# More attention blocks beside the weight jobs, and the two halves of each head exchanged by DMA

### What is the reference?

```python
xn = _layernorm(x)
q = xn @ Wq.T + bq; k = xn @ Wk.T + bk; v = xn @ Wv.T + bv      # 16 heads of 64
q = q * cos + _rotate_half(q) * sin                             # the same for k
# _rotate_half(x) = concatenate([-x[..., 32:], x[..., :32]])
s = softmax(q @ k.T / 8) @ v @ Wo.T + bo
# feed-forward part, every act_qdq with one scale for the whole tensor
xq = act_qdq(xn)
up = act_qdq(xq @ lpbq_dequant(w_up).T)
gate = act_qdq(xq @ lpbq_dequant(w_gate).T)
gate = act_qdq(gate * fixed_qdq_u16(sigmoid(gate)))
o = act_qdq(gate * up)
x = x + s * silu(o @ lpbq_dequant(w_down).T)
```

### Which lines change?

`MIX` goes from 11 to 13, so the same jobs are spread over 13 blocks, and the three passes have 19 blocks instead of 21. The matmuls with `rotm` go; instead four DMAs per unit copy `kb` to `ks` in SBUF with the groups of 32 partitions exchanged in twos, and the sine table carries the sign. Loads and tables of the opening are in another order: the identity alone is waited for, `wvT` comes in four pieces, and four of the plain sums move to VectorE. The stores around the softmax bound move, VectorE takes `out_copy` of a block after the first tile of the next one, and the order of the output pass and of the last loads changes. `wo_sb` and `ogr` change places.

```diff
-LNB = [(0, 1), (1, 2), (2, 4)] + [(i, i + 4) for i in range(4, NT, 4)]
+LNB = [(0, 2), (2, 4), (4, 6), (6, 8)] + [(i, i + 4) for i in range(8, NT, 4)]
-MIX = 11
+MIX = 13
-GATE = spread(MIX, [4, 8, 8, 8, 8, 8, 4])
-PROD = spread(MIX + 6, [2, 6, 6, 6, 6, 6, 6, 6, 4])
-OUT = spread(MIX + 14, [4, 12, 12, 12, 8])
+GATE = spread(MIX, [3, 9, 9, 9, 9, 9])
+PROD = spread(MIX + 6, [4, 6, 6, 6, 6, 6, 6, 6, 2])
+OUT = spread(MIX + 14, [6, 12, 12, 12, 4])
...
-        for u in range(NU):
-            kind, tg, p2 = units[u]
-            sp.wait_ge(S_("rope_add"), u + 1)
-            sp.dma_start((k_scr, q_scr)[kind][2 * p2:2 * p2 + 2, :, tg * 512:(tg + 1) * 512]
-                         .rearrange("h p t -> p h t"), ko[u % 3]).then_inc(S_(f"k_out{u % 3}"), 16)
+        sp.dma_start(bias_bc, bo.broadcast_to((128, D))).then_inc(S_("bo_in"), 16)
+        def shift_halves(u):
+            sp.wait_ge(S_("kb_made"), 2 * (u + 1))
+            if u >= 3:
+                sp.wait_ge(S_("rope_add"), u - 2)
+            for r in range(4):
+                sp.dma_start(ks[u % 3][32 * r:32 * r + 32, :, :],
+                             kb[u % 3][32 * (r ^ 1):32 * (r ^ 1) + 32, :, :]) \
+                    .then_inc(S_(f"k_shift{u % 3}"), 16)
+
+        for u in range(NU + 2):
+            if u < NU:
+                shift_halves(u)
+            if u >= 2:
+                kind, tg, p2 = units[u - 2]
+                sp.wait_ge(S_("rope_add"), u - 1)
+                sp.dma_start((k_scr, q_scr)[kind][2 * p2:2 * p2 + 2, :, tg * 512:(tg + 1) * 512]
+                             .rearrange("h p t -> p h t"), ko[(u - 2) % 3]) \
+                    .then_inc(S_(f"k_out{(u - 2) % 3}"), 16)
...
-        store_gu(2)
-        store_gu(3)
+        for n in range(2, 8):
+            store_gu(n)
         sp.wait_ge(S_("bound_dve"), 5)
...
-        for ci in range(MIX, NBLK):
-            if ci % NQ == 0 and ci // NQ + 1 < PAIRS:
-                sp.wait_ge(S_("pv_done"), ci)
+        for ci in range(MIX, NBLK + 1):
+            if ci > MIX and ci % NQ == 1 and ci // NQ + 1 < PAIRS:
+                sp.wait_ge(S_("pv_done"), ci - 1)
                 load_pair(ci // NQ + 1)
...
+                if t == NI + 4:
+                    for k in range(4):
+                        sp.wait_ge(S_(f"o_out{k}"), 16 * NI // 4)
+                    sp.wait_ge(S_("pv_done"), NBLK - NQ)
+                    load_group(0)
...
+        sp.wait_ge(S_("pv_done"), NBLK)
+        sp.dma_start(wo_sb, woT.rearrange("(c p) e -> p c e", p=128)).then_inc(S_("wo_in"), 16)
         for k in range(4):
             sp.wait_ge(S_(f"o_out{k}"), 16 * NP // 4)
-        load_group(0)
-        sp.wait_ge(S_("pv_done"), NBLK - NQ)
-        sp.dma_start(wo_sb, woT.rearrange("(c p) e -> p c e", p=128)).then_inc(S_("wo_in"), 16)
+        load_group(1)
...
-        pool.wait_ge(S_("x_in3"), 16)
-        pool.dma_start(wvT, wqkvT[:, 2 * D:3 * D].rearrange("(c p) e -> p c e", p=128)) \
-            .then_inc(S_("wv_in"), 16)
+        pool.wait_ge(S_("x_in0"), 16)
+        for k in range(4):
+            pool.dma_start(wvT[:, 2 * k:2 * k + 2, :],
+                           wqkvT[k * 256:(k + 1) * 256, 2 * D:3 * D].rearrange("(c p) e -> p c e", p=128)) \
+                .then_inc(S_(f"wv_in{k}"), 16)
...
-        pe.wait_ge(S_("consts_in"), 96)
+        pe.wait_ge(S_("ident_in"), 16)
...
-        def rotate(u):
-            pe.wait_ge(S_("kb_made"), 2 * (u + 1))
-            if u >= 1:
-                pe.wait_ge(S_("rope_sin"), u)
-            pe.matmul(P3[:, 0:512], rotm, kb[u % 3][:, 0, :], start=True, stop=True)
-            pe.matmul(P3[:, 512:1024], rotm, kb[u % 3][:, 1, :], start=True, stop=True) \
-                .then_inc(S_("rot_pe"), 1)
...
         def rope_sin(u):
             kind, tg, p2 = units[u]
-            dve.wait_ge(S_("rot_pe"), u + 1)
-            dve.tensor_tensor(ks[u % 2], P3.rearrange("p (h t) -> p h t", h=2),
+            dve.wait_ge(S_(f"k_shift{u % 3}"), 64 * (u // 3 + 1))
+            dve.tensor_tensor(ks[u % 3], ks[u % 3],
                               stab[:, tg * 512:(tg + 1) * 512].unsqueeze(1).broadcast_to((128, 2, 512)),
                               ALU.mult).then_inc(S_("rope_sin"), 1)
...
-        for ci in range(MIX, NBLK):
+        for ci in range(MIX, NBLK + 1):
...
-            for k in range(max(2, len(work))):
+            if ci == NBLK:
+                out_copy(NBLK - 1)
+            for k in range(max(4, len(work))):
+                if k == 0 and MIX < ci < NBLK:
+                    out_copy(ci - 1)
...
-            out_copy(ci)
-        norm_rcp(NBLK - 1)
```

More of the change, by code:

```diff
@@ L41, with lag @@
 START = 3
-MIX = 11
+MIX = 13
+def lag(i):
+    return 2 if i < 4 else 3 if i < 10 else 4 if i < 16 else 5 if i < 22 else 6
 def spread(first, counts):
@@ L50, in spread @@
         t += n
-    assert t == NP
+    at_[NBLK] = range(t, NP)
     return at_
-GATE = spread(MIX, [4, 8, 8, 8, 8, 8, 4])
-PROD = spread(MIX + 6, [2, 6, 6, 6, 6, 6, 6, 6, 4])
-OUT = spread(MIX + 14, [4, 12, 12, 12, 8])
+GATE = spread(MIX, [3, 9, 9, 9, 9, 9])
+PROD = spread(MIX + 6, [4, 6, 6, 6, 6, 6, 6, 6, 2])
+OUT = spread(MIX + 14, [6, 12, 12, 12, 4])
 def build_core():
@@ L90, in build_core @@
     rcp_scr = scr("rcp_scr", [2, 128, 8], F32)
[L93 to L97, removed]
     selm = np.zeros((128, 30), np.float32)
@@ L101, in build_core @@
     identc = nc.inline_tensor(np.eye(128, dtype=BF), "c_ident").ap()
-    rotc = nc.inline_tensor(rot.astype(BF), "c_rot").ap()
     selc = nc.inline_tensor(selm.astype(BF), "c_sel").ap()
@@ L106, in build_core @@
     ident = sb("ident", [128, 128], BF16)
-    rotm = sb("rotm", [128, 128], BF16)
     sel = sb("sel", [128, 32], BF16)
     bqk_sb = sb("bqk_sb", [128, 16], F32)
-    bv_bc = sb("bv_bc", [128, D], BF16)
-    bo_bc = sb("bo_bc", [128, D], BF16)
+    bias_bc = sb("bias_bc", [128, D], BF16)
     stat = sb("stat", [128, 7 * NT], F32)
@@ L127, in build_core @@
     srow = [sb(f"srow{i}", [128, 8], F32) for i in range(2)]
-    Z0, Z1, Z2, Z3, Z4 = 65536, 32768, 49152, 32768, 22528
+    Z0, Z1, Z2, Z3, Z4 = 65536, 32768, 49152, 34816, 22528
     ZT = Z0 + Z1 + Z2 + Z3 + Z4
@@ L148, in build_core @@
     kc = [at(f"kc{i}", [128, 2, 512], BF16, o3 + 6144 + i * 2048) for i in range(2)]
[L149 to L153, removed]
+    ks = [at(f"ks{i}", [128, 2, 512], BF16, o3 + 10240 + i * 2048) for i in range(3)]
+    ko = [at(f"ko{i}", [128, 2, 512], BF16, o3 + 16384 + i * 2048) for i in range(3)]
+    sq = [at(f"sq{i}", [128, 2, 512], BF16, o3 + 22528 + i * 2048) for i in range(3)]
+    xqb = at("xqb", [128, 1024], BF16, o3 + 28672)
+    xqf = at("xqf", [128, 1024], F32, o3 + 30720)
     x_q = at("x_q", [128, ND, TOK], BF16, o1)
@@ L159, in build_core @@
     eb = [at(f"eb{i}", [128, 512], F32, o3 + i * 2048) for i in range(6)]
-    wT = [at(f"wT{i}", [128, ND, 128], BF16, o3 + 26624 + i * 2048) for i in range(3)]
+    wT = [at(f"wT{i}", [128, ND, 128], BF16, o3 + 28672 + i * 2048) for i in range(3)]
     rbc_m = [at(f"rbc_m{i}", [128, QB], F32, o3 + 12288 + i * 2048) for i in range(2)]
@@ L179, in build_core @@
     obf = [at(f"obf{i}", [128, PW], BF16, o3 + 16384 + i * 2048) for i in range(4)]
[L180 to L183, removed]
+    ogr = [at("ogr0", [128, NI, 512], BF16, o0), at("ogr1", [128, NI, 512], BF16, o3)]
+    wo_sb = at("wo_sb", [128, ND, D], BF16, o0 + 24576)
+    s_sb = [at(f"s_sb{i}", [128, D], BF16, o0 + 40960 + i * 2048) for i in range(2)]
+    xres = [at(f"xres{i}", [128, D], BF16, o0 + 45056 + i * 2048) for i in range(2)]
     gsl = [at(f"gsl{i}", [128, D], F32, o0 + 49152 + i * 4096) for i in range(2)]
@@ L190, in build_core, with job_bank @@
     out_banks = lambda ci: P2 if ci < MIX else (P2, P3)[ci % 2]
+    def job_bank(i):
+        return P3[:, (i % 2) * 512:(i % 2 + 1) * 512]
     sEb = [sE[:, 32 * i:32 * i + 32] for i in range(4)]
@@ L290, in store_v @@
                 .then_inc(S_(f"v_out{i % 2}"), 16)
[L292 to L295, removed]
+        load_x(0)
+        load_x(1)
+        sp.dma_start(ident, identc).then_inc(S_("ident_in"), 16)
+        load_x(2)
+        load_x(3)
+        for dst, src in ((bias_bc, bv.broadcast_to((128, D))), (sel[:, 0:30], selc),
+                         (bqk_sb, bqk)):
             sp.dma_start(dst, src).then_inc(S_("consts_in"), 16)
@@ L341, in sp_program @@
         sp.dma_start(scal[0:1, 32:48], red_scr[8:9, 0:16]).then_inc(S_("bsum_in"), 16)
-        store_gu(2)
-        store_gu(3)
+        for n in range(2, 8):
+            store_gu(n)
         sp.wait_ge(S_("bound_dve"), 5)
         sp.dma_start(red_scr[9:10, 0:8], scal[0:1, 56:64]).then_inc(S_("bound_out"), 16)
-        store_gu(4)
-        store_gu(5)
+        store_gu(8)
         sp.wait_ge(S_("bound_out"), 16)
@@ L351, in sp_program @@
         load_pair(1)
-        for n in range(6, 4 * NUG):
+        for n in range(9, 4 * NUG):
             i = job_no["A", n]
@@ L369, in sp_program @@
```

(129 more changed lines are left out.)

### What did one profiled run look like?

How to read it: one execution, slowest core, us unless ns; L and a number is a source line. 1 busy time by engine, 2 the same in 40 slices (tenths; PEclk the granted TensorE clock), 3 DMA queues, 4 the chain that set the end, 5 groups by cost and what they waited for, 6 DMA issues and landing times.

```text
span 2029.1 us, 27833 instructions; the slowest of 8 cores (2010.5 to 2029.1 us)
## 1 busy us (share of the span) xinstructions
PE 1868.8 (92%) x8960; PEld 674.8 (33%) x8960; DVE 1221.9 (60%) x1533; ACT 1488.0 (73%) x1669; POOL 229.6 (11%) x317
## 2 busy tenths in 40 slices
PE   4999999889999999999997777789999988899998
PEld 2544333333333333333332111122222222234443
DVE  3874977576666566666646888867676644302223
ACT  6853444468788888888889999999999999950000
POOL 0000000001111111111101111112111111220000
PEclk9999999999999999999999999999999999999999
DMA  6973112464444644464426666779999799932231
GB/s 160 235 175 94 58 61 79 143 205 131 145 125 127 198 142 143 130 178 141 132 88 207 244 214 213 265 238 283 318 316 321 237 276 269 294 96 81 99 117 68
DMA packets 169167, 357.13 MB, mean 176 GB/s; under 512 B 51012, under 2 KB 75588, under 8 KB 166980
## 3 DMA queue, kind: packets, MB, share of 16 engines
q1 hardware_dynamic: 150132, 300.56, 45.8%
q0 software_dynamic: 18896, 54.81, 10.4%
HBM read 208.24 MB, written 146.93 MB: 175 GB/s over the span
## 4 chain that ended last, share of the span: by engine, by line
PE 58%; DMA 19%; ACT 16%; DVE 5%; issue 1%; SPq 0%; DVEq 0%; ACTq 0%; POOLq 0%
PE P L638 15%; ACT pt L820 13%; DMA t_scr<-gtmp 10%; PE P L589 8%; PE P L710 8%; PE P L689 6%; PE P L655 6%; DMA gin<-t_scr 5%; PE P L567 4%; PE P L691 4%; PE P L727 3%; ACT gtmp L828 2%; DVE gtmp L1147 2%; PE P L632 2%; PE P L610 1%
## 5 line engine op out<-in xcount | busy, mean ns | idle before, releaser
L820 ACT ACTIVATE pt<-P,scbc 128x1024 bf16<-128x1024 f32 x1024 | 1076.3, 1292 | 8.3 <-PE P L657 8.3
L655 PE MATMUL P<-ktq 64*128 64x512 bf16 x1024 | 387.5, 379 | 104.2 <-ACT pt L820 58.5
L689 PE MATMUL P<-pt,vpair 128*128 128x512 bf16 x1024 | 400.4, 391 | 9.0 <-DVE ev L1074 8.5
L657 PE MATMUL P<-ktq 64*128 64x512 bf16 x1024 | 396.7, 388 | 0.0
L691 PE MATMUL P<-pt,vpair 128*128 128x512 bf16 x1024 | 389.8, 381 | 0.0
L638 PE MATMUL P<-x_q,wT 128*128 128x512 bf16 x1536 | 366.2, 382 | 1.6 <-ACT eb L799 1.1
L655 PEld LDWEIGHTS P<-ktq 64*128 64x128 bf16 x1024 | 94.5, 92 | 545.7 <-issue 539.0
L1043 DVE TENSOR_REDUCE amx<-eb 128x1 f32<-128x512 f32 x192 | 129.7, 682 | 211.0 <-ACT eb L799 211.0
L799 ACT ACTIVATE eb<-P 128x512 f32<-128x512 f32 x192 | 114.6, 597 | 146.3 <-PE P L638 132.9
L638 PEld LDWEIGHTS P<-x_q,wT 128*128 128x128 bf16 x1536 | 150.6, 99 | 186.6 <-issue 10.9
L689 PEld LDWEIGHTS P<-pt,vpair 128*128 128x128 bf16 x1024 | 98.1, 96 | 241.8 <-issue 241.1
(11 more groups left out here) (107 smaller groups left out, 1926.9 us busy)
## 6 DMA issues: line engine op xcount, KB each, us to landing
gin<-t_scr SPq DMA_DIRECT2D x96, 512.0 KB, 9.8
up_scr<-eb SPq DMA_DIRECT2D x96, 256.0 KB, 3.2
gate_scr<-eb SPq DMA_DIRECT2D x96, 256.0 KB, 2.8
gin<-gate_scr SPq DMA_DIRECT2D x48, 512.0 KB, 4.6
t_scr<-gout SPq DMA_DIRECT2D x48, 512.0 KB, 3.0
gout<-up_scr SPq DMA_DIRECT2D x48, 512.0 KB, 12.1
t_scr<-gtmp SPq DMA_DIRECT2D x48, 512.0 KB, 9.2
v_scr<-vst SPq DMA_DIRECT2D x32, 384.0 KB, 5.2
```

The lines of the kernel that those rows point to most:

```text
L655: pe.matmul(sc[:, 0:QB], b[0:64, j * 128:(j + 1) * 128], b[0:64, q0:q0 + QB], start=True, stop=True, tile_position=(0, 0))
L657: pe.matmul(sc[:, QB:2 * QB], b[64:128, j * 128:(j + 1) * 128], b[64:128, q0:q0 + QB], start=True, stop=True, tile_position=(64, 0)).then_ ...
L689: pe.matmul(acc[:, 0:QB], vb[:, j, 0:128], pt[j % 4][:, 0:QB], start=(j == 0), stop=(j == NK - 1))
L820: act.activation(pt[j % 4], (P0, P1)[j % 2], AF.Exp, bias=scbc[:, 8 + pp:9 + pp], scale=0.125)._wait_ge(S_("score_pe"), g + 1) \
```

### How long did it take before?

| | us |
|---|---|
| time, median of 3 runs | 2087.59 (2028.64 to 2225.88) |
| time of the profiled execution | 2030.32 |
| its span, slowest core | 2029.1 |
| PE busy | 1868.8 (92%) |
| ACT busy | 1488.0 (73%) |
| DVE busy | 1221.9 (60%) |
| POOL busy | 229.6 (11%) |

### What happened to the run time?

The edit hardly moved the run time (-0.27%).

| | before | after |
|---|---|---|
| time, median of 19 runs each, us | 2029.3 (2023.07 to 2225.88) | 2020.82 (2016.75 to 2201.66) |
| ratio, 95% interval | | 0.9973 (0.9963 to 0.9984) |
| time of the profiled execution, us | 2030.32 | 2016.75 |
| its slowest core, us | 2029.1 (core 5) | 2015.7 (core 2) |
| its fastest core, us | 2010.5 (core 7) | 1990.6 (core 5) |

The kernel became 0.3% faster, about 5.5 us by the ratio (its interval allows 3.2 to 7.5), where 41 were forecast. The profiled execution of the changed kernel is the shortest of its 19, so its difference from the one before (13.6 us) flatters the change.

A forecast was written before the change was run, and what follows sets the result against it. The prediction took a different engine to bound each stage. Savings of 8, 19, 4 and 10 us, together 41, came off 2029 us to give 1987 us, range 1958 to 2025.

The forecast's parts named there:

- Opening: Start of the kernel: identity first and wvT in four pieces let PE start some 10 us earlier; counted as 8 us.
- Projections: Projection units: two of four rotation and norm matmuls leave PE, 0.45 us times 48 units, 21 us; counted as 19.
- buffers three deep cover some 12 us: Projections: the exchange's transfers sit where buffers three deep cover some 12 us; part of the 19 us term.
- Transition: Before attention: 18 us of the chain hang on a store ahead of the first exponential, mostly covered by jobs; counted as 4.
- Two more blocks: Attention: two more blocks beside jobs save 14 us; with the passes in 19 blocks, counted as 10 us.
- the rival: Passes do not fit, VectorE's queue holds attention back, late exchange transfers keep projections at the old pace: 2045 us; no separate chance.

### Why was the prediction wrong?

The forecast was 41 us off 2029, in four terms: 8 for the opening, 19 for the projections, 4 for the transition to attention, 10 for the two more blocks. The time fell by 5.5 us (ratio 0.9973, 0.9963 to 0.9984). The direction was right and 2020.8 us lay in the range; the size was not. In each pair of neighbouring cores (0 and 1, 2 and 3, and so on) one is slower, and the time is that of the slowest of the eight; "undisturbed" means the other of a pair.

- **Opening, 8 us: right.** The last value came 7.2 us sooner on an undisturbed core, 5.4 on the slowest.
- **Projections, 19 us: right on one core of each pair, mis-sized on the other.** The unit fell from 4.52 to 4.09 us and the product with the sine table from 1.22 to 0.69 us, as forecast. The stage lost 17 to 18 us on four cores, but 9 to 13 on the other four. There, from 155 to 215 us, its slowest transfer landed 7.3 to 10.0 us after issue (5.1 to 7.1 on the faster cores; median 2.0 to 2.3 on all), VectorE's longest wait for one was 7.6 to 11.2 us (5.5 to 6.3), and PE lost 5 to 9 us (0 to 1). Part of that is the clock: on those four cores alone it was at 1.2 GHz for 3.4 to 6.8 us there, behind a wait of PE. With the rotation back on PE, and nothing else undone, the kernel took 11 us more. The step that failed is that buffers three deep cover some 12 us of the exchange: they cover one late landing, and not a run of them that holds VectorE, then ACT, then PE. The Trainium skill (DMA: Bandwidth & Descriptors, Anatomy of one DMA — SWDGE (gpsimd) path) gives a transfer issued from GpSimd a fixed cost of about 2.0 us. These 64 KB transfers are issued from SyncE, and their median lies near it; up to 10.0 us under load shows what such a figure leaves out.
- **Transition, 4 us: wrong sign up to the first exponential.** The forecast priced a store of 18 us in the chain "ahead of the first exponential". That is a misreading: on that core the first exponential started at 416.4 us, and the store, landing at 427.2, held ACT for 5.9 us after that, in block 0. That wait did go (block 0 took 63.8 us on the slowest core and 58.1 on the quickest; after, 53.9 to 55.2 on all, like its neighbours). But the way to the first exponential took 4.5 us more on the undisturbed core and 5.9 on the slowest. ACT now waits for the last rotated unit ahead of its first copies, and PE for it (4.5 us); then PE waits 8.8 us for the bound. The exchange is most of it: with the rotation back on PE the way was 3 to 4 us shorter. Computing the bound 6.8 us sooner moved the first exponential by nothing, since its two small transfers then took 14.0 us instead of 6.9 (one core of each kernel), among stores and weight loads. Moving the last norms forward gave 2 to 3 us there. Which order would win it back was not tried.
- **Two more blocks, 10 us: nothing, and this is the largest single miss.** The forecast said that a block with jobs takes 57 us, 32 of them jobs, and that the other 25 replace the 32 of a block bound by ACT: 14 us for two blocks, less 4 for the passes. That PE is full beside jobs was right: its steps there take 0.860, 1.307 or 2.587 us (without a job, with a transpose, with a product), the same in both kernels, and these add up to the whole stretch of 643 us; a block takes 58.5 us. The 25 were somewhat small: 32 steps without a job take 27.5 us of PE, so two blocks are worth 9.5 us and not 14. The step that failed is that nothing else would wait: the change spreads the same 247 jobs over 64 more steps, and with that PE waits at the start of six of the 13 blocks for VectorE to copy the last block's output, 7.4 us in all, where it waited nowhere before. VectorE is still dequantising, or PE's job meanwhile is too short to cover the copy. Another 2 us went to a lower clock in block 0. So the stretch with jobs grew by 64.8 us (643 to 708) and 64.5 came off behind; first to last exponential took 1369.2 us before and 1369.5 after. With 11 blocks put back, and the output pass one block later, it took 1370.6 us on an undisturbed core and the kernel 2020.7, and the six waits were gone. Whether 13 blocks with an earlier copy would keep the 9.5 us was not tried.
- **The passes do not fit: the rival was half right.** On the slower core of each pair the output pass ended 12 to 21 us behind the last exponential. The load of the last projection's weights (`wo_sb`), issued behind it in the same queue, came 4.6 us late for PE on the slowest core, VectorE's last output copy, also behind it, 5.2 us late on another, and the stretch from the last exponential to the end grew from 230.4 to 238.1 us on the slowest core. With 8 of the 48 output tiles left out the wait for `wo_sb` was gone, though two cores still waited 6.9 and 4.2 us for the copy. In the kernel before the late pass was paid too, in the 29th to 31st block of attention (8 us over 96 on the slowest core), so most of this moved rather than being new. The rival's other half, the exchange holding the projections at the old pace, did not happen.

The main cause of the small result: the two more blocks brought 0 of their 10 us, because new waits of PE for VectorE's output copy and a lower clock (9.5 us) ate what they save (9.5 us). On the slowest core, which sets the time, the exchange brought 12 us instead of 19, and the way to the first exponential cost 6 instead of giving 4; there 9 us came off between the first and the last exponential and 8 went on behind it. Of the terms only the opening and the exchange are worth anything: 7 and 18 us on an undisturbed core, 5 and 12 on the slowest. In the profiled executions the undisturbed core gained 19 us and the slowest 13; the profiled one was the shortest of the changed kernel, and where the rest, down to 5.5 us, goes is not shown.

Why one core of a pair is slower was not settled. It was one core in each pair (1, 3, 5 and 6 before; 1, 2, 4 and 7 after), and so not a fixed one. The Trainium skill (HBM Reference, Specifications (TRN2)) says that the two cores of a domain share its bandwidth; the traces do not contradict that, but it alone does not make one core of the two the slower. TensorE's clock was at 1.2 GHz for 40 to 44 us on the slower cores after the change and 21 to 27 on the others, each time within 14 us behind a pause of PE of 1.3 us or more. It can be a cause of the difference or follow from the waits; no run here separates the two.

### What carries over to other kernels?

To find which engine sets the pace of a stretch, take the time of each kind of step from the starts of its instructions: if the kinds, times their counts, add up to the stretch, and the short ones are shorter than the other engine's work, it is this engine. The busy share of overlapping records cannot tell. To price spreading work over more steps, take the pace of a step with and without the work from those starts, and then ask what else has its place fixed by the spreading: here a copy of VectorE at each block's start, which cost as much as the spreading saved. A term won on an undisturbed core is not won in the time until the neighbour's core has it too; read all cores, and take the slower one of a pair for the sum. When passes run to the end of a stage, look at what stands behind them in the same in-order queue.

### What was not expected of the hardware?

- Transfers of 32 bytes and 4 KB took 3.1 and 3.8 us on one core in one order, and 5.6 and 8.4 us on another core when issued 7 us earlier, beside stores of 256 KB, weight tiles of 512 KB and a load of 3 MB issued just behind them: the whole head start was lost. Over eight cores the 4 KB took 2.5 to 5.2 us in the one and 6.9 to 10.2 in the other.
- Four SBUF-to-SBUF transfers of 64 KB per unit raised the DMA share from 0.19 to 0.51 from 200 to 300 us, while their median landing was 2.0 us; the slowest, early in the projections, took 10.0 us.
